# A two-layer quantised feed-forward kernel: the weight preparation is cut into pieces that stand between the pieces of the first tiles

## The edit

The five weights no longer stand ahead of the tiles. `magnitude`, `round_weight`, `clip`, `turn_weight`, `place` and the loads of each quarter of a weight are single calls in the steps, at places of their own; all of w1 and part of w2 stand in step 0, the rest up to `down` in steps 0 to 6. A tile enters in step i-1 in place of step i, and each engine has a new order of calls, in the loop too. The clip writes bf16 over the rounded f32 in place, so the two small ternary buffers fall away. All eight PSUM banks take turned weights and are shared out anew, and this sharing also holds in the loop. The residual copy of x is loaded by a transfer of its own (`load_xb`); the first tile's hidden rows lie in the home of `down`. One wait per engine for all weights is replaced by waits for the quarter that is used. Every engine's step is rewritten like that of TensorE, whose beginning is shown.

```diff
-    LOOP_FROM, LOOP_TO, LAST = 8, TILES, TILES + 6
+    LOOP_FROM, LOOP_TO, LAST = 10, TILES, TILES + 8
...
+    def first(u, tile):
+
+        return isinstance(u, int) and u == 0 and tile == 0
+
+    def schedule(eng, step):
...
-        y_sb = [sb(f"y_{n}", [P, D]) for n in range(2)]
-
         arena = sb("arena", [P, 2 * KI * D])
 
-        raw = [arena[:, n * KI * D:(n + 1) * KI * D] for n in range(2)]
-        raw.append(gate_up_t[:, :, :, :].rearrange("p a k o -> p (a k o)").bitcast(F32))
         wide = [arena[:, n * INNER:(n + 1) * INNER] for n in range(8)]
         hid = wide[0:2]
+        hid_first = down_t[:, :, :].rearrange("p k o -> p (k o)").bitcast(F32)[:, 0:INNER]
+        in_place = gate_up_t[:, :, :, :].rearrange("p a k o -> p (a k o)").bitcast(F32)
+        raw = [[in_place[:, n * INNER:(n + 1) * INNER] for n in range(CHUNKS)],
+               [wide[n] for n in (1, 2, 3, 0)], wide[4:8]]
         inter = wide[2]
         inter_t = wide[3].rearrange("p (h t) -> p h t", h=HIGH)
         fly0, fly1 = wide[4:6]
         rounded = wide[6].bitcast(BF16)[:, 0:INNER]
         narrow = wide[7].bitcast(BF16)
-        hq0_t = narrow[:, 0:INNER].rearrange("p (k t) -> p k t", k=KI)
+        hq0_t = sb("hq0_t", [P, KI, P], BF16)
+        y_sb = [wide[6][:, (2 + n) * D:(3 + n) * D] for n in range(2)]
         hq1_t = narrow[:, INNER:2 * INNER].rearrange("p (k t) -> p k t", k=KI)
         scratch = sb("scratch", [P, INNER], BF16)
         low_half = sb("low_half", [P, 2, D])
-        tern = [scratch[:, :], low_half[:, :, :].rearrange("p a b -> p (a b)").bitcast(BF16)]
-        tern_last = [wide[2].bitcast(BF16)[:, n * INNER:(n + 1) * INNER] for n in range(2)]
+        junk = low_half[:, :, :].rearrange("p a b -> p (a b)").bitcast(BF16)
...
-            (("gate", 1, 4), ("up2", 2, 4), ("up1", 2, 1)),
-            (("up2", 0, 4), ("inter", 0, 4), ("had", 0, 4), ("had", 1, 4), ("up1", 3, 1)),
-            (("had", 3, 4), ("second", 0, 2)),
-            (("x0_t", 0, 1), ("up1", 0, 1), ("inter", 1, 4), ("inter", 2, 4), ("had", 2, 4), ("h", 1, 2), ("h", 3, 2)),
-            (("gate", 0, 4), ("gate", 3, 4), ("y", 0, 5), ("down", 0, 5)),
-            (("up2", 1, 4), ("up2", 3, 4), ("inter", 3, 4), ("x1", 0, 3), ("x1_t", 0, 3)),
-            (("gate", 2, 4), ("up1", 1, 1), ("h", 0, 2)),
-            (("x0", 0, 0), ("y", 1, 5), ("h", 2, 2)))
-
-        SQUARES = (("h", 0, 2), ("x0", 0, 0), ("v", 0, 2))
+            (("weight", 2, 0), ("x1_t", 0, 5), ("up2", 0, 5), ("up2", 2, 5), ("weight", 21, 2), ("weight", 23, 2), ("weight", 14, 1), ("weight", 7, 0), ("up2", 3, 5), ("weight", 18, 1), ("inter", 3, 5)),
+            (("h", 2, 4), ("weight", 39, 6), ("gate", 1, 5), ("x0", 0, 1), ("weight", 4, 0), ("total", 2, 1), ("weight", 16, 1), ("weight", 17, 1), ("weight", 25, 2), ("weight", 9, 0)),
+            (("weight", 0, 0), ("had", 3, 6), ("weight", 3, 0), ("h", 0, 4), ("weight", 20, 2), ("h", 3, 4), ("weight", 32, 4), ("gate", 2, 5), ("weight", 22, 2), ("total", 4, 3), ("y", 0, 6), ("up1", 2, 2)),
+            (("total", 0, 0), ("had", 2, 6), ("up1", 3, 3), ("h", 1, 4), ("weight", 10, 1), ("total", 1, 0), ("weight", 34, 5), ("up2", 1, 5), ("gate", 3, 5), ("y", 1, 6), ("weight", 8, 0)),
+            (("weight", 37, 6), ("weight", 11, 1), ("up1", 0, 2), ("inter", 1, 5), ("weight", 24, 2), ("weight", 35, 5), ("inter", 2, 5)),
+            (("x1", 0, 5), ("weight", 38, 6), ("weight", 33, 5), ("gate", 0, 5), ("inter", 0, 5), ("weight", 13, 1), ("had", 0, 5), ("weight", 26, 2), ("weight", 31, 3), ("weight", 19, 1), ("had", 1, 5)),
+            (("weight", 1, 0), ("x0_t", 0, 2), ("second", 0, 4)),
+            (("weight", 27, 3), ("total", 3, 2), ("weight", 28, 3), ("weight", 29, 3), ("weight", 12, 1), ("weight", 5, 0), ("up1", 1, 2), ("weight", 6, 0), ("weight", 15, 1), ("down", 0, 6), ("weight", 30, 3), ("weight", 36, 5)))
+
+        SQUARES = (("h", 0, 3), ("x0", 0, 1), ("v", 0, 3))
+
+        ONCE = ("weight", "total")
...
-        SLOT = [2, 0, 1, 0, 1]
-        weight_turned = [banks[n][:, :].bitcast(BF16) for n in (0, 1)]
+        SLOT = [0, 1, 2, 1, 2]
...
+        def ternary(k, n):
+
+            return raw_part(k, n).bitcast(BF16).rearrange("p (h a c) -> p h a c", h=2, a=2)[:, :, 0, :]
+
+        def hid_of(u, tile):
+
+            return hid_first if first(u, tile) else hid[tile % 2]
...
+                if k >= UP:
+                    sp.wait_ge(w_turned, turned(k - 2, n))
+                sp.dma_start(raw_part(k, n).rearrange("p (o d) -> p o d", d=width),
+                             src[:, n * rows:(n + 1) * rows, :]).then_inc(raw_loaded[SLOT[k]][n], 16)
...
+            def load_xb(u, tile):
+                if has(u, tile - 2):
+                    sp.wait_ge(x1_ready, done(u, tile - 2, 1))
+                sp.dma_start(xb[tile % 2][:, :], x_rows[bass.ds(u * (2 * P) + tile * P, P), :])\
+                    .then_inc(xb_loaded[tile % 2], 16)
...
-                m = CHUNKS * k + n
-                dve.wait_ge(w_rounded, m + 1)
-                if m >= 2:
-                    dve.wait_ge(w_turned, 2 * (m - 1))
-                nc.vector.tensor_scalar(half(k, n), raw_part(k, n), MAGIC, -1.0, ALU.subtract, ALU.max)\
+                dve.wait_ge(w_rounded, CHUNKS * k + n + 1)
+                nc.vector.tensor_scalar(ternary(k, n), raw_part(k, n).rearrange("p (h c) -> p h c", h=2), MAGIC, -1.0, ALU.subtract, ALU.max)\
                     .then_inc(w_clipped, 1)
...
-            total_of(0)
-            for k in range(4):
-                turn_weight(k, 0)
-                if k < UP:
-                    total_of(k + 1)
-                for n in range(1, CHUNKS):
-                    turn_weight(k, n)
-            pe.wait_ge(rows_loaded, 16 * 5)
-            pe.wait_ge(w_ready, 2 * CHUNKS * 4)
-            pe.wait_ge(bias_made, 2)
-
-            def prepare(i):
-
-                if i == 0:
-                    total_of(DOWN)
-                    for n in range(CHUNKS):
-                        turn_weight(DOWN, n)
-                    pe.wait_ge(w_ready, 2 * CHUNKS * 5)
-
+                bank_free("weight", 2 * m + h, 0, 0)
+                for b in range(8):
+
+                    at = (2 * h + b % 2) * D + b // 2 * P if by_rows else (8 * h + b) * P
+                    last = nc.tensor.transpose(bank("weight", 2 * m + h)[:, :].bitcast(BF16)[:, b * P:(b + 1) * P],
+                                               ternary(k, n)[:, at // (2 * D), at % (2 * D):at % (2 * D) + P], ident_h[:, :])
+                last.then_inc(w_turned, 1)
...
             def step(u, i):
+                if first(u, i):
+                    magnitude(W1, 0)
+                if first(u, i - 2):
+                    round_weight(GATE, 2)
+                if has(u, i - 5):
+                    keep_x1(u, i - 5)
+                if first(u, i - 3):
+                    magnitude(DOWN, 0)
+                if has(u, i - 4):
+                    round_h(u, i - 4)
+                if has(u, i - 2):
+                    take_x0(u, i - 2)
+                if has(u, i - 5):
+                    round_x1(u, i - 5)
+                if has(u, i - 4):
+                    take_h(u, i - 4, 0)
+                if first(u, i - 2):
+                    magnitude(UP, 2)
+                if first(u, i):
+                    magnitude(W1, 1)
+                if has(u, i - 4):
+                    take_h(u, i - 4, 1)
+                if first(u, i - 1):
+                    magnitude(GATE, 1)
...
             def step(u, i):
-                if has(u, i):
-                    cond0(u, i)
+                if first(u, i):
+                    total_of(W1)
+                    turn_weight(W1, 0, 0)
+                    turn_weight(W1, 0, 1)
+                if has(u, i - 6):
+                    had128(u, i - 6, 2)
+                if has(u, i - 5):
+                    cond1(u, i - 5)
+                if has(u, i - 6):
+                    had128(u, i - 6, 3)
+                if has(u, i - 3):
+                    up1(u, i - 3, 3)
+                if first(u, i - 6):
+                    turn_weight(DOWN, 2, 1)
+                if first(u, i):
+                    turn_weight(W1, 1, 0)
+                if has(u, i - 2):
+                    turn_x0(u, i - 2)
+                if first(u, i - 6):
+                    turn_weight(DOWN, 3, 0)
+                if first(u, i - 3):
+                    turn_weight(UP, 1, 1)
+                if first(u, i - 5):
+                    turn_weight(DOWN, 0, 1)
+                if first(u, i):
+                    turn_weight(W1, 1, 1)
                 if has(u, i - 4):
-                    gate(u, i - 4, 0)
-                    gate(u, i - 4, 1)
+                    turn_h(u, i - 4, 0)
+                    turn_h(u, i - 4, 1)
+                if first(u, i - 1):
+                    turn_weight(W2, 1, 0)
+                if first(u, i - 2):
+                    total_of(UP)
+                    turn_weight(GATE, 2, 0)
```

(101 more changed lines are left out.)

831 lines of the change are left out of this document (518 added, 313 removed).

## What the kernel has to compute

```python
def weight_quant(w):                       # on each of the five weights, 2048 x 512 or 512 x 2048
    scale = 1.0 / jnp.clip(jnp.mean(jnp.abs(w)), EPS)
    return jnp.clip(jnp.round(w * scale), -1.0, 1.0) / scale
# layer 0: cond = einsum('bct,bcd->bdt', x, weights[subject]) + bias[subject]
h = gelu(silu(bitlinear(cond, w1) + b1))   # bitlinear: rms norm, act_quant, times weight_quant(w)
x = x + bitlinear(layer_norm(h) , w2) + b2
# layer 1: cond = einsum('bct,bcd->bdt', x, weights[condition])
gate, up = act_quant(cond) @ wq_gate.T, act_quant(cond) @ wq_up.T
x = x + act_quant(fwht(silu(gate) * up)) @ wq_down.T
```

## Baseline

| what | value |
|---|---|
| median of three runs | 1113.01 us |
| the profiled execution, its time / its span | 1113.84 us / 1112.0 us |
| PE busy (TensorE matmul) | 960.7 us, 86% |
| DVE busy (VectorE) | 956.9 us, 86% |
| ACT busy (ScalarE) | 936.4 us, 84% |
| POOL busy (GpSimd) | 430.8 us, 39% |
| mean granted TensorE clock | 0.948 |

### One profiled run, no edit

How to read it: one execution, slowest core, us unless ns; L and a number is a source line. 1 busy time by engine, 2 the same in 40 slices (tenths; PEclk the granted TensorE clock), 3 DMA queues, 4 the chain that set the end, 5 groups by cost and what they waited for, 6 DMA issues and landing times.

```text
span 1112.0 us, 19762 instructions
## 1 busy us (share of the span) xinstructions
PE 960.7 (86%) x5740; PEld 606.6 (55%) x5838; DVE 956.9 (86%) x985; ACT 936.4 (84%) x1140; POOL 430.8 (39%) x812
## 2 busy tenths in 40 slices
PE   0543549999999999999999999999999999999872
PEld 0442225566666666666666666666666666655541
DVE  1774444999999999999999999999999999999664
ACT  6765568999999999999999999999999999998531
POOL 0000343444454444444444444545444444443110
PEclk9765779999999999999999999999999999999986
DMA  9580000000000000000000000000000000000000
GB/s 361 203 340 1 13 12 12 13 23 22 23 22 22 21 21 21 21 21 21 21 21 21 21 20 21 21 12 20 21 13 20 21 21 21 20 11 11 11 11 19
DMA packets 27877, 43.81 MB, mean 39 GB/s; under 512 B 11716, under 2 KB 11972, under 8 KB 26436
## 3 DMA queue, kind: packets, MB, share of 16 engines
q1 hardware_dynamic: 27844, 43.40, 11.2%
HBM read 35.00 MB, written 8.39 MB: 39 GB/s over the span
## 4 chain that ended last, share of the span: by engine, by line
PE 65%; issue 6%; ACT 4%; DVE 1%; POOL 1%; ACTq 0%; POOLq 0%; DVEq 0%
PE pB L1109 24%; PE pB L1166 16%; PE pB L1154 9%; PE pB L1097 8%; PE pB L1124 3%; PE pB L1180 2%; PE pB L1091 2%; ACT arena L662 1%; ACT scratch L644 0%; ACT arena L702 0%; ACT arena L633 0%; DVE arena L857 0%; DVE arena L934 0%; ACT L682 0%; ACT L637 0%
## 5 line engine op out<-in xcount | busy, mean ns | idle before, releaser
L1109 PE MATMUL pB<-gate_up_t,xq_t 128*128 128x512 bf16 x993 | 243.0, 382 | 4.3 <-DVE xq_t L916 2.3
L1109 PEld LDWEIGHTS pB<-gate_up_t,xq_t 128*128 128x128 bf16 x1024 | 98.1, 98 | 132.8 <-DVE xq_t L916 14.5
L1097 PE MATMUL pB<-ident,arena 128*128 128x128 f32 x1024 | 145.2, 275 | 8.9 <-ACT arena L655 8.9
L1097 PEld LDWEIGHTS pB<-ident,arena 128*128 128x128 f32 x1024 | 125.8, 143 | 46.2 <-ACT arena L655 9.3
L1154 PEld LDWEIGHTS pB<-had,arena 128*128 128x128 f32 x1024 | 129.1, 191 | 27.0 <-issue 15.9
L1154 PE MATMUL pB<-had,arena 128*128 128x128 f32 x1024 | 138.3, 278 | 5.4 <-ACT arena L689 4.5
L1109 PE MATMUL pB<-w_t,xq_t 128*128 128x512 bf16 x509 | 133.7, 389 | 5.8 <-ACT xq_t L628 4.9
L1166 PE MATMUL pB<-w_t,arena 128*128 128x512 bf16 x480 | 124.8, 380 | 12.0 <-ACT arena L662 10.2
L872 DVE SCALAR_TENSOR_TENSOR arena<-pB,col,b_rows 128x512 f32<-128x512 f32 x128 | 95.0, 744 | 36.3 <-PE pB L1109 35.8
L1166 PE MATMUL pB<-down_t,arena 128*128 128x512 bf16 x480 | 121.2, 383 | 2.6 <-ACT arena L709 0.7
L856 DVE TENSOR_TENSOR arena<-arena 128x1024 f32<-128x1024 f32 x96 | 117.3, 1222 | 1.5
(11 more groups left out here) (111 smaller groups left out, 1989.6 us busy)
## 6 DMA issues: line engine op xcount, KB each, us to landing
x<-in_x_dram SPq DMA_DIRECT2D x32, 256.0 KB, 2.6
out_dram<-y SPq DMA_DIRECT2D x32, 256.0 KB, 2.1
gate_up_t<-in_L_ffn_w_dram SPq DMA_DIRECT2D x4, 1024.0 KB, 8.8
arena<-in_L_ffn_w_dram SPq DMA_DIRECT2D x4, 1024.0 KB, 13.4
arena<-in_L_ffn_w_gate_dram SPq DMA_DIRECT2D x4, 1024.0 KB, 19.5
arena<-in_L_ffn_w_up_dram SPq DMA_DIRECT2D x4, 1024.0 KB, 6.1
arena<-in_L_ffn_w_down_dram SPq DMA_DIRECT2D x4, 1024.0 KB, 8.6
cw<-in_L_cond_weights_dram SPq DMA_DIRECT2D x128, 16.0 KB, 1.9
```

The costliest lines, as they stand in the source:

```text
L1097: last = nc.tensor.transpose(dst[:, b * P:(b + 1) * P], src[:, (first + b) * P:(first + b + 1) * P], ident[:, :])
L1109: last = nc.tensor.matmul(dst[:, :], x_t[:, k, :], w_t[:, k, n * D:(n + 1) * D], start=(k == 0), stop=(k == KD - 1))
```

## A guess before measuring

It took TensorE to bound the kernel from 196 to 1008 us, but not the start. Its terms, start 43 us and loop 3 us of gain, gave 1113 - 43 - 3 = 1067 us, 8 times in 10 between 1042 and 1092 us.

## On the chip

The edit saved 1.5% of the run time.

The changed kernel takes 1095.08 us (median of four runs, 1094.19 to 1096.4) against 1111.7 us for the kernel before, measured beside it: a ratio of 0.9853 with a 95% interval of 0.9829 to 0.9877. It is faster, but by 16.6 us and not by the 46 us forecast.

The account below looks back on a forecast made before the run.

Parts of the forecast that it names:

- The start: Weight work laid over the first tiles' pipeline fill: entry about 45 us for 85.4, first finished tile about 180 us, 43 us earlier.
- the passage between: First tile from entry to last operation: 137.5 us before, estimated the same, as other weight pieces fill its gaps.
- The loop: From 196 to 1008 us: matmuls stay, new order wins at most TensorE's 16.2 us idle time, put at 3 us gain.
- The rival: Loop's new order and PSUM bank sharing cost 2 us on some 28 tiles, 56 us, ending about 1123 us; slower 0.05.
- The drain: End of the kernel, 104 us with TensorE busy 71.8 us: keeps its chain of one tile, nothing counted.
- the clip: Clip of the weights, now in place: same size as before, no term in the sum.
- The second load of x: Separate load of x for the residual: said to be off the path, no term in the sum.

## Looking back

### Why the prediction was right on the side and wrong in size

**The start: right, and it is the main cause of the gain.** The prediction said that the weights laid over the first tiles would let the first tile enter at about 45 us in place of 85.4 and be finished at about 180 us in place of 222.9, 43 us earlier. It entered at 44.3 and was finished at 182.7, 40.2 us earlier; the passage between, taken as unchanged at 137.5 us, was 138.4. With all weight pieces put ahead of the tiles again and the rest of the change kept, the kernel took 1124.04 us in place of 1095.08, and the first tile was finished at 212.7 us: the overlap is worth 30 of the 40 us.

**The loop: the step that failed.** The prediction took the loop as bound by TensorE, busy 795.8 of 812 us, and put the new order of calls and sharing of banks at 3 us of gain, since its idle time there, 16.2 us, was the most that an order could win. It measured 21.0 us of loss: the 31 distances from the first tile's last operation to the last tile's took 906.4 us where they had taken 885.4, in the loop 29.56 us a tile for 28.80. That is the term that was mis-sized, 3 us of gain for 21 us of loss, and it makes up most of the miss: 40.2 earlier at the first tile, 21.0 given back, 19.2 left in the profiled executions, and 16.6 us between the medians (the profiled execution of the kernel before was 2.1 us above its median, that of the changed kernel 0.9 us below).

That TensorE bound the old loop holds, and more strongly than the prediction had it: 98 of its 5838 products are missing from that trace, so its idle time was less than 16.2 us. But idle time bounds only what an order can win, not what it can lose. The main cause of the loss is a wait of TensorE that the new order and the new banks put into each tile, at the transposition of the hidden rows. Two of the three things which that transposition or the one behind it needs come out of TensorE's own product with the second condition's matrix: ScalarE copies that product and only then rounds the hidden rows, and VectorE reads the copy ahead of the operation that frees the bank. They are ready 3.7 us after the product starts, and TensorE has work for 3.15 us. Before, ScalarE rounded the rows ahead of the copy, and TensorE came to the transposition 2.68 us after the product without waiting. After, the first transposition starts 0.70 us late and the second 0.2 us, 0.9 us in a tile that is 0.76 us longer.

These waits lie where the time answers. With ScalarE's rounding of the hidden rows put ahead of its copy in the changed kernel too, the copy came later, VectorE waited 0.74 us for it, the wait of TensorE in the trace rose from 0.54 to 1.08 us, and the loop from 29.56 to 30.17 us a tile. One VectorE reduction of about 0.67 us more, in 22 steps, just ahead of the operation that makes the input of the product with the second condition's matrix, cost 8.3 us; the same reduction elsewhere in VectorE's order cost 0.3 us. The last operation of the tile before, which stands in front of that operation, isn't what holds TensorE up: with it moved away, the wait at the first transposition stayed at 0.54 us.

**The rival was the right place, at less than half its size.** The strongest way to the other side was named as the loop's new order and sharing of PSUM banks, at 2 us more for each of some 28 tiles. It was 0.76 us more for each. The prediction named no wait by which it would come.

**The drain and the clip: right.** From 1000 to 1112 us before and from 980 to 1092 us after, both the last 112 us, TensorE is busy 79.5 and 80.5 us. The clip of a quarter of a weight takes 1.22 us in both kernels. The second load of x was put off the path; it ends no wait of any compute engine in the loop, but it was not taken out by itself.

**What stays open.** That the loop lost its 0.76 us a tile through these waits is worked out from the traces and supported by the runs that made them longer. No run brought back 28.80 us. Six changes of order or banks were tried: a new dealing of three banks, an early copy of the second layer's input, and both together left the loop at 29.5 to 29.6 us a tile; three others made it 0.4 to 2.2 us a tile slower. In most of them TensorE's wait turned up at another call or behind another releaser, since three paths end within 1.1 us of one another. In the steps written out ahead of the loop the tiles are 29.3 us apart in the new order; why the loop of two steps takes some 0.25 us more is not known. The old order under the new start was not built, and 10 of the 40 us at the start are not divided between the clip in place, the banks and the later entry.

### What to carry to other kernels

Price a change of order in the loop apart from the change at the start, times the number of tiles: here 0.76 us a tile gave back half of what the start won. The idle time that the profile shows is no upper bound of what a new order can cost. For each call of the engine that binds, ask what it needs, which of its own earlier calls started that, and how much work stands between: here 3.15 us stood where 3.7 us were wanted. Follow the ring around once before moving a call in it, since taking away one wait only shows the next one if several end together.

### What was not expected of the hardware

Most operations took the same time in either loop: VectorE's last operation of a tile 750 ns at the median, and four bf16 products of 128x512 start 0.86 us after the four before them (538.67 to 539.54 us before, 514.98 to 515.84 us after), 0.216 us each at a granted clock of 1.00. The Trainium skill, "TensorE: Matmul & The Clock Gate", section "Wait — 56ns, not 53.3ns?", has 215.7 ns for such a product once the clock is at 2.4 GHz, and the trace agrees.

One VectorE operation is slower after, the one that scales the rows of 2048 by g, here from 300 to 900 us:

```profile
L880 DVE SCALAR_TENSOR_TENSOR arena<-arena,col,g_rows x21: 2342/2344/2347, 299.0 to 874.9; 128x2048 f32<-128x2048 f32 x21
```

```profile
L1002 DVE SCALAR_TENSOR_TENSOR arena<-arena,col,g_rows x20: 2350/2526/2715, 318.7 to 881.1; 128x2048 f32<-128x2048 f32 x20
```

In the changed kernel it takes 2.35 us in one tile and 2.70 us in the next, all through the loop. What lengthens it was not looked for. VectorE idles some 0.5 us before the next call that waits for TensorE, so it need not cost time, but no run shows that it costs none.

At the start the granted clock was higher where TensorE had more work: over the first 84 us it was 0.94 after and 0.79 before, with TensorE busy 35.8 and 30.8 us, and from 84 to 196 us 0.88 and 0.75, with TensorE busy 88.5 and 62.3 us of 112. With all weight pieces put ahead of the tiles again it was 0.78 and 0.79, with TensorE busy 31.4 and 71.2 us. So more of the start was granted 2.4 GHz and less 1.2 GHz, a gain that the prediction hadn't counted and that no run prices by itself.
